# One order for FFN slots and attention steps, and attention scores issued two and two with their waits in front

## The diff under test

The three calls `ffn(0)`, `mha()`, `ffn(1)` become functions of one slot or one step, and every engine walks the same list:

```diff
+EARLY = 6
+CLEAR_SLOT, INPUT_SLOT = 72, 102
-TURN_AGAIN, LOGITS_AGAIN = 205, 221
+AGAIN, TURN_AGAIN, LOGITS_AGAIN, RANK_AGAIN = 160, 172, 178, 190
+STACK_HEADS = {26: ("stack", 0), 27: ("stack", 1), 28: ("constant", 0), 29: ("stack", 2), 30: ("stack", 3)}
+STEPS_BESIDE = {125: 2, 126: 2, 127: 2, 128: 4, 129: 4, 130: 4, 131: 3, 132: 3, 133: 3, 134: 3}
+SLOTS_BEHIND = (260, 266, 272, 278, 290, 294, 298, 302)
...
+def schedule():
+
+    order, s, t = [], 0, -V_AHEAD
+    for at in range(-V_AHEAD, TILES + O_BEHIND):
+        order.append((0, at))
+        order += [(2, s + i) for i in range(STEPS_BESIDE.get(at, 0))]
+        s += STEPS_BESIDE.get(at, 0)
+    for at in range(s, MHA_END):
+        order.append((2, at))
+        if at in SLOTS_BEHIND:
+            order.append((1, t))
+            t += 1
+    return order + [(1, at) for at in range(t, TILES + O_BEHIND)]
...
-            ffn(0)
-            mha()
-            ffn(1)
+            slots, step = (ffn(0), ffn(1)), mha()
+            for phase, at in SCHEDULE:
+                (step if phase == 2 else slots[phase])(at)
```

```diff
-                    if STEPS <= s < STEPS + E - 1:
+                    q, odd = (s - RANK_AGAIN) // 2, (s - RANK_AGAIN) % 2
+                    if s >= RANK_AGAIN and not odd and q < 3 * (E - 1):
+                        rank(q)
```

The blanket waits at the two borders become waits for the one thing needed: a bank, a buffer, or a batch's fold. On PE, scores come two and two:

```diff
-                for s in range(MHA_END):
+                def step(s):
                     i = s - LAG
-                    if s < STEPS:
-                        score(s)
-                    if 0 <= i < STEPS:
-                        score_t(i)
-                    if i % GH == 2 and GH <= i < STEPS + GH:
+                    if s % 2 == 0:
+                        scores = [a for a in (s, s + 1) if a < STEPS]
+                        turned = [a for a in (i, i + 1) if 0 <= a < STEPS]
+                        for a in scores:
+                            score_free(a)
+                        for a in turned:
+                            score_t_free(a)
+                        for a in scores:
+                            score(a)
+                        for a in turned:
+                            score_t(a)
+                    if i % GH == 3 and GH <= i < STEPS + GH:
                         context(i // GH - 1)
```

More of the change, by code:

```diff
@@ L74, in small_bank_uses @@
 def small_bank_uses():
-    uses = [("stack", 0), ("stack", 1), ("constant", 0)]
+    uses = []
     for s in range(MHA_END):
@@ L105 @@
 SMALL_USES = small_bank_uses()
+TAIL_USES = [("out", GROUPS - 1), ("outT", B - 1), ("output", B - 1)]
+SMALL_USES = [use for use in SMALL_USES if use not in TAIL_USES]
 SMALL_TURN = {use: at for at, use in enumerate(SMALL_USES)}
+def schedule():
[10 more added lines that the diff above has]
+    return order + [(1, at) for at in range(t, TILES + O_BEHIND)]
+SCHEDULE = schedule()
 class Chain:
@@ L468, in bank_free @@
                     if TURN[use] < 2:
+                        if f == 1 and TURN[use] == 0:
+                            pe.wait_ge(m_max, STEPS)
+                        elif f == 1:
+                            pe.wait_ge(on_ready, GROUPS - 1)
                         return
@@ L559, in outputs @@
                         pe.wait_ge(free, u)
+                    if u == TILES and half == 0:
+                        pe.wait_ge(x_mha, B + 1)
+                    elif u == TILES:
+                        pe.wait_ge(m_exp, STEPS)
                     e = slice(half * G, (half + 1) * G)
@@ L562, in outputs, with slot @@
                            wo[:, j % 2, 0, e, :], wo[:, j % 2, 1, e, :]).then_inc(done, 1)
-                if f == 1:
-                    pe.wait_ge(x_mha, B + 1)
-                query(0)
-                for t in range(-V_AHEAD, TILES + O_BEHIND):
+                def slot(t):
+                    if t == -V_AHEAD:
+                        query(0)
                     g, k = t // QT, t % QT
@@ L736, in mha @@
                         G = group_of(s, PUT_STACK[c])
-                        if G is not None and 1 <= G < GROUPS:
+                        if G is not None and 2 <= G < GROUPS:
+                            small_free(("stack", 2 * G + c))
                             stack(G, c)
@@ L892, in outputs, with slot @@
                     last.then_inc(o_act, 1)
-                if f == 1:
-                    act.wait_ge(x_mha, B + 1)
-                query(0)
-                for t in range(-V_AHEAD, TILES + O_BEHIND):
+                def slot(t):
+                    if t == -V_AHEAD:
+                        query(0)
                     g, k = t // QT, t % QT
@@ L920, in ffn @@
                         prep_exp(n + 1, score_bank(("logits", n + 1)))
+                    if f == 0 and k == 2 and g in STACK_HEADS:
+                        what, i = STACK_HEADS[g]
+                        if what == "stack":
+                            stack(i // 2, i % 2)
+                        else:
+                            constant()
                     if f == 0 and k < 2 and 1 <= g <= H:
@@ L972, in copy_output, with step @@
                         act.wait_ge(proj_mm, b)
-                    activation(oO[:], mcb[:], ACT.Copy).then_inc(ont_ready, 1)
-                stack(0, 0)
-                stack(0, 1)
-                constant()
-                for s in range(MHA_END):
+                    activation(oO[:], small_bank(("output", b))[:], ACT.Copy).then_inc(ont_ready, 1)
+                def step(s):
                     i = s - LAG
@@ L1000, in mha @@
                         softmax(i)
-            ffn(0)
-            mha()
-            ffn(1)
+                return step
+            slots, step = (ffn(0), ffn(1)), mha()
+            for phase, at in SCHEDULE:
+                (step if phase == 2 else slots[phase])(at)
         @block.vector
@@ L1056, in ranks, with rank @@
                     own.link(v.tensor_tensor(cnt[:, :, 0:E - k], cnt[:, :, 0:E - k], cmp_[:, :, 0:E - k], ALU.subtract))
+            def rank(s):
+                k, part = s // 3 + 1, s % 3
+                own.settle()
+                lower, upper, won = pr[:, :, 0:E - k], pr[:, :, k:E], cmp_[:, :, 0:E - k]
+                if part == 0:
+                    own.then(v.tensor_tensor(won, lower, upper, ALU.is_ge))
+                elif part == 1:
+                    own.then(v.tensor_tensor(cnt[:, :, k:E], cnt[:, :, k:E], won, ALU.add))
+                else:
+                    own.then(v.tensor_tensor(cnt[:, :, 0:E - k], cnt[:, :, 0:E - k], won, ALU.subtract))
             def mask_best():
```

259 lines of the change are left out of this document (155 added, 104 removed).

## The computation

```python
x = x + 0.5 * ffn(layernorm(x))      # 8 heads, 8 experts each for values and for outputs, top 2 by a gate
x = x + attn(layernorm(x))           # 16 heads of 8 columns, softmax over 512 keys
x = x + 0.5 * ffn(layernorm(x))      # the same weights again
# ffn: q, k, values of 8 gated experts; softmax(q k^T); context; 8 gated output experts
# attn: qkv, scores = q k^T / sqrt(8), softmax, times v, output projection
```

## Baseline

| | us |
|---|---|
| median of 3 runs | 1616.42 (1614.16 to 1616.83) |
| the profiled execution, its own time | 1618.6 |
| its span, first to last instruction | 1616.8 |
| PE busy, DVE busy, ACT busy, POOL busy | 1511.2, 1308.7, 1218.9, 1048.9 |
| mean granted TensorE clock, share of full | 0.958 |

### One profiled run, no edit

The page is one execution under the profiler, slowest core; times in us unless marked ns, Lnnn a source line. Parts: engine busy times, 40 slices in busy tenths (PEclk is TensorE's granted clock), DMA queues, the critical chain, the costliest instruction groups (busy, mean ns, idle before and its releaser), DMA issues. The chain is left out here.

```text
span 1616.8 us, 26116 instructions
## 1 busy us (share of the span) xinstructions
PE 1511.2 (93%) x7313; PEld 1121.1 (69%) x7313; DVE 1308.7 (81%) x3507; ACT 1218.9 (75%) x3606; POOL 1048.9 (65%) x1781
## 2 busy tenths in 40 slices
PE   4898999999999999868888978999999999999997
PEld 3677778888888888633333326788888888888884
DVE  6789889988998878647886846898898889888884
ACT  2777888888888888617776756788888888888884
POOL 4577877777777766664654304677777777776765
PEclk7899999999999999958998968999999999999999
DMA  6144432233333223200000002223333223222320
GB/s 190 40 157 144 157 131 105 105 106 110 124 122 114 105 105 105 78 1 1 1 1 1 1 0 105 79 105 120 113 124 120 105 105 112 105 105 105 123 93 33
DMA packets 42197, 147.75 MB, mean 91 GB/s; under 512 B 2500, under 2 KB 25670, under 8 KB 25670
## 3 DMA queue, kind: packets, MB, share of 16 engines
q1 hardware_dynamic: 42054, 146.09, 25.7%
HBM read 128.26 MB, written 17.83 MB: 90 GB/s over the span
## 5 line engine op out<-in xcount | busy, mean ns | idle before, releaser
L853 ACT ACTIVATE vt<-bank,gate 128x128 f32<-128x128 f32 x1024 | 293.2, 372 | 178.1 <-PE bank L422 159.3
L1440 POOL TENSOR_TENSOR vt<-vt 128x256 f32<-128x256 f32 x256 | 195.1, 762 | 262.4 <-DVE vt L1162 262.2
L1176 DVE SCALAR_TENSOR_TENSOR ot<-bank,gn,ot 128x128 f32<-128x128 f32 x1024 | 288.4, 344 | 80.3 <-ACT ot L890 48.4
L890 ACT ACTIVATE ot<-bank,gn 128x128 f32<-128x128 f32 x1024 | 292.8, 371 | 29.3 <-PE bank L422 22.6
L1162 DVE SCALAR_TENSOR_TENSOR vt<-bank,gate,vt 128x128 f32<-128x128 f32 x1024 | 286.0, 342 | 7.7 <-PE bank L422 5.8
L1463 POOL TENSOR_TENSOR ot<-ot 128x256 f32<-128x256 f32 x256 | 200.5, 783 | 83.3 <-DVE ot L1176 80.9
L1185 DVE TENSOR_TENSOR pt<-bank,pt 128x512 fp32r<-128x512 f32 x256 | 175.9, 687 | 81.2 <-ACT pt L878 80.6
L420 PE MATMUL bank<-wv,xhl 128*128 128x512 f32 x512 | 225.3, 440 | 16.4 <-ACT vt L853 14.6
L420 PE MATMUL bank<-wo,chl 128*128 128x512 f32 x512 | 209.1, 408 | 22.4 <-DVE chl L1145 18.2
L1290 DVE TENSOR_REDUCE mmax<-bank 128x1 f32<-128x512 f32 x256 | 162.1, 683 | 58.7 <-PE bank L659 57.9
L422 PE MATMUL bank<-wv,xhl 128*128 128x512 f32 x512 | 204.5, 399 | 0.0
(11 more groups left out here) (183 smaller groups left out, 3176.7 us busy)
## 6 DMA issues: line engine op xcount, KB each, us to landing
wv<-wv_split SPq DMA_DIRECT2D x56, 1024.0 KB, 4.8
wo<-wo_split SPq DMA_DIRECT2D x56, 1024.0 KB, 4.8
wv_split<-wv SPq DMA_DIRECT2D x8, 1024.0 KB, 5.1
wo_split<-wo SPq DMA_DIRECT2D x8, 1024.0 KB, 7.8
rawv<-in_L_ffn_v_w SPq DMA_DIRECT2D x8, 512.0 KB, 6.6
rawo<-in_L_ffn_o_w SPq DMA_DIRECT2D x8, 512.0 KB, 8.6
out_x<-xs SPq DMA_DIRECT2D x4, 256.0 KB, 5.6
xs<-in_L_attn_x SPq DMA_DIRECT2D x1, 768.0 KB, 7.9
```

Of the source, the lines that this page charges most:

```text
L853: last = activation(vt[:, u % 2, e * P:(e + 1) * P], gb[0][:, e * P:(e + 1) * P], ACT.Copy, scale=gate[:, n % 2, k, h * E + e:h * E + e + 1])
L890: last = activation(ot[:, u % 2, e * D:(e + 1) * D], gb[2][:, e * D:(e + 1) * D], ACT.Copy, scale=gn[:, j % 2, k, e:e + 1])
L1176: last = v.scalar_tensor_tensor(o, gb[3][:, e * D:(e + 1) * D], gn[:, j % 2, k, G + e:G + e + 1], o, ALU.mult, ALU.add)
L1440: own.link(g_.tensor_tensor(a[:, 0:2 * P], a[:, 0:2 * P], a[:, 2 * P:4 * P], ALU.add))
```

## Expected

DVE was taken as nearest to full in the middle, with half-idle engines at both handovers. Terms -28 + 4 + 0 - 6 - 1 + 9.5 - 19 = -40.5 us took the median 1616.4 to 1576, range 1553 to 1601.

## Measured

New time over old: 0.9876, so faster.

| | before | after |
|---|---|---|
| median, us | 1616.62 (1614.16 to 1617.24) | **1596.66** (1593.18 to 1598.04) |
| ratio | | 0.9876, 95% interval 0.9856 to 0.9896 |
| span of the profiled execution | 1616.8 | 1596.1 |

The changed kernel is 20 us faster; 40 were forecast. For every run I read four marks in the trace: the start of the row minimum of tile 125, the row maxima of steps 30 and 255, and the row minimum of FFN 1's tile 5.

The account below looks back on a forecast made before the run.

Parts of the forecast that it names:

- Up to tile 125: FFN 0: four stacks and the constant go into slots where PE never rests; +4 us, bounds 3 and 7.
- Ranks: Late middle: ranking operations join DVE's row maxima, half of the idle time there absorbing them; +9.5 us, bounds +6 and +12.6.
- The stall at 873: Middle: the wait for a stack on POOL goes, as FFN 1's normalising is 20 steps earlier; -6 us.
- The warmer start: Start of the middle, at 731.3: PE's clock is kept up by the scores in the way in; -1 us.
- Way out: From attention into FFN 1: steps 256 to 285 overlap four FFN slots; 51 us for 69.9, -19, bounds -28 and -10.
- Way in: From FFN 0 into attention: steps 0 to 29 use idle time of slots 125 to 134; 47 us for 75.1, -28.
- my ring: Slots 128 to 131 and 133: chain of row maximum, scores, output experts, ACT and DVE; 4.5 us per slot, others 3.2.
- The pairs: Middle: four scores issued at once leave DVE's idle 2.3 us per group; 0 us, bounds -32 or -16 and +15.
- (2), the coupling: Rival, middle: pairs couple DVE and ACT, each ACT copy delaying row maxima; +15 us, 1591; chance 14%.
- (1): Rival, middle: pairs shorten it, DVE's idle time halving; -16 us, 1560; chance 15%.
- (3): Rival, FFN 0's drain: its chain is longer, POOL or ACT being late; +12 us, 1588; chance 9%.
- (4), the clock: Rival, middle: shorter PE work and longer gaps drop the clock to 1.2 GHz; +76 us, 1652, slower than before; chance 6%.

Follow-up runs that it names:

- a_singles: Changed kernel with scores issued one by one, each behind its own wait, and the context product at its old step; 1577.69 us, ratio 0.9762.
- a_uncoupled: Changed kernel with row-maximum waits in front of the two plain scores and exponential waits in front of the two transposed ones; 1599.81 us, ratio 0.9910.
- a_late_steps: Changed kernel without attention steps beside FFN 0's slots 125 to 127; they go beside slots 128 to 135; 1598.16 us, ratio 0.9893.
- a_filler: Changed kernel with two extra copies of the first score of each set of four, from step 160 on, while PE waits; 1597.20 us, ratio 0.9916.
- s_again: The changed kernel with single scores and the context at its old step, unchanged, measured again on another chip; 1578.85 us, ratio 0.9806.
- a_pairs_early: Changed kernel with pairs only up to step 159, then single scores and the context at its old step; 1590.65 us, ratio 0.9878.
- s_threes: Changed kernel with single scores and old context step, plus three attention steps beside each of slots 128 to 135; 1582.62 us, ratio 0.9833.
- s_rank_pack: Changed kernel with single scores and old context step, plus ranking operations three at a time at every eighth step; 1589.81 us, ratio 0.9846.
- b_pairs: Kernel before with only the pairs put in: four matmuls behind their four waits, context one step later; 1621.83 us, ratio 1.0043.

## Looking back

### Why half of the forecast gain came

*Up to tile 125* (+4): +3.5. (The mark lies at 655.6 to 657.3 in three executions of the old order and at 658.5 to 661.1 in those of the new, so a single difference is good to 2 us or so.) *Ranks* (+9.5, half of the idle time absorbing): leaving out the 9.7 us of operations gives 6.5, which is 9.7 less the 3.2 of idle time that I let them fill, so the term stands. (The granted clock of middle 2 rose from 0.88 to 0.96 with it, so the match may be in part luck.) *The stall at 873* (-6): its sixteen steps took 20.9 us before and 16.9 in a_singles, but the 32 steps in front of them, where the preparation of FFN 1 now lies, take 5.2 us more (28.0, then 33.2): it moved and did not go. In all, middle 2 of a_singles is 2.1 us longer than before, where ranks and stall together make 3.5. *The warmer start* (-1) did not come either: steps 30 to 48 took 15.8 us before and take 17.7 with pairs, 18.5 and 19.4 with singles; why is not shown.

*Way out* (-19): -19.9. 51 us were forecast for it and 50.2 came. But half of the gain I did not see for what it was: I took the low clock of 963.7 to 974.4 as a property of the kernel, and it belongs to some executions.

*Way in* (-28): -19.7. From the maximum of step 6 to that of step 30 it took 33.6 us, where I had 31.9, and 31.3 in a_singles. The sum is near, its parts less so: four of the slots took 5.4 to 6.3 us from output sum to output sum, where my ring had 4.5; in a_singles two of the four took 4.45. What failed is "two row maxima each, mostly beside PE's work, add 1" for slots 125 to 127: the first seven steps took 21.6 us where I had 15. The timeline shows why:

```profile
675.58 1.28 DVE L1399 TENSOR_REDUCE mmax<-bank 128x1 f32<-128x512 f32 x2
676.78 0.68 DVE L1261 TENSOR_TENSOR chl<-bank,chl 128x512 fp32r<-128x512 f32 x1
...
677.51 0.79 PE L456 MATMUL bank<-wo,chl 128*128 128x512 f32 x1 [3.39 <-DVE chl L1261]
```

The row maxima stand in front of the split of the context, for which PE's output experts wait: PE is idle for 3.39 us, where it was 2.17 before, and then runs at 1.2 GHz (0.79 in place of 0.50).

*The pairs* (0) are **the step that failed**: with the later context that came with them they account for 10 to 11 us of the 13.3 by which the middle missed, and for 18 to 19 in all. The text gives `oT` "about 0.5 us per group" and then says "and the lighter PE gives as much back elsewhere. I take 0." In middle 1 a group takes 14.50 us and not 14.04, and DVE idles 2.90 us in it and not 2.46. The 0.5 came, as 0.54 us in front of the fifth maximum, at a set that the exponential releases; nothing gave it back. The other half of the argument held at its place: DVE "then has s-1, s and s+1 left, three as before", and its idle time behind the stacks is 1.75 us per group, 1.66 before. Per row maximum DVE idles 0.216 us (27.2 / 126) where it was 0.146 (20.3 / 139). The 8.5 us of middle 2 are nearly three times what 0.5 us per group makes in its six groups, and for the two handovers (3.7 and 2.9 us) the prediction had no price for the pairs at all.

I had named three signs of being wrong. The middle differs from 203 by 14.5 us, four slots took over 5 us, and the half clock shows in the middle: all three came.

Of the rivals, *(2), the coupling*, has nearly the right price (+15, 1591) and part of the mechanism: ACT does hold the plain scores up once in every group of middle 1, behind the copy `oT`. That this is not the whole is shown by a_uncoupled, which takes it away and is no faster; and that the price fits is luck, since most of the pairs' loss in the middle, 8.5 us, lies in middle 2 and is not explained by it. *(1)* did not come: PE's saving turned into waiting, 17.7 us. *(3)* fits the way in as to size (8 us more, 12 named), but in slots 125 to 127 and not behind them. *(4), the clock*, came in pieces: half clock in the middle (granted 0.92, before 0.94), far from half of it. The Trainium skill (TensorEngine Tiling (Array Packing), PSUM Bottleneck) has it that packing does not speed the reading of PSUM. The trace agrees, 683 ns a row maximum now and 684 before. The Trainium skill (TensorE: Matmul & The Clock Gate, "A second HAM failure mode: psum-queue depth-cycling") tells of a bf16 kernel whose short idle times between groups of matmuls make the clock swing. The traces here show a swinging clock in pairs and singles alike (middle 2 at 0.88 and 0.94), though not that these idle times are its cause; and at a higher clock middle 2 was 0.7 us shorter in a_late_steps and 2.4 longer in a_filler.

What stays open: in middle 1 the cost of the joined waits is shown, place and size, but not how it divides between maxima and exponentials. In middle 2, where DVE has ranks between its maxima, three different edits (separate waits, the context in front, the filler) each left 97 to 101 us. With the ranks in place only kernels with pairs and late context both taken out came lower, and not always: 89.7 in a_singles and s_again, 93.4 in a_pairs_early, 97.0 in s_threes and 97.7 in s_rank_pack, each from one profile and the last three with longer stretches at half clock. In b_pairs, where no ranks stand there, pairs and late context cost only 0.6 us. Which chain holds middle 2 was not found. Nor is it shown what decides in which executions the clock falls, there and in the way out.

The fastest kernel is a_singles: the new order with the old way of issuing scores, 1577.69, ratio 0.9762 (0.9737 to 0.9788); measured again it had 1578.85, ratio 0.9806 (0.9769 to 0.9843).

### What to carry to other kernels

Joining the waits of several instructions delays the first of them to the last event of all, and everything behind it on that engine. Ask for every joined wait which event ends last, from the ends of the instructions and not only from the name in the profile: it named DVE where the exponential on ACT had released PE. A term put at 0 because a gain "elsewhere" cancels a loss needs a row for that gain. Here DVE was nearest to full and not PE, and issuing four matmuls as one set bought nothing to pay for it. Test a change that does several things as several kernels: here the reordering was worth 28 to 39 us, by the cluster of before, and pairs with the later context cost 18 to 19, which do not divide into two sums. Where times come in clusters, take a profile from each before a gain is put down to the change.

### What the runs showed of the hardware

Two executions of the same kernel took 60.1 and 70.1 us for one stretch, at a granted clock of 0.97 and 0.76; the 276 us in front of it were the same to 0.1 us. And PE's busy share of a stretch can't be read without its clock: s_threes had PE busy 86.2 of 97.0 us at 0.84, s_again 78.4 of 89.7 at 0.94, with the same matmuls, since at half clock each counts as longer busy (a context 1.91 and not 1.05 us). Four matmuls of 32 rows in distinct row strips started within 0.01 us of one another (780.05 and 780.06, 0.50 and 0.49 us each).
